# Cross attentions of a two-layer decoder: row-tiled score matmuls, another order of VectorE's work, weights laid out before the launch

### Which function is being tuned?

```python
def L0_xattn(h, ctx, wq, wk, wv, wo, rel_bias):      # no scale, a bias by relative position
    q, k, v = heads(h @ wq), heads(ctx @ wk), heads(ctx @ wv)
    w = softmax(einsum('bhtd,bhsd->bhts', q, k) + bias_of(rel_bias), axis=-1)
    return merge(einsum('bhts,bhsd->bhtd', w, v)) @ wo

def L1_xattn(h, ctx, side, wq_w, wk_w, wv_w, proj_w, proj_b):
    q, k, v = heads(h @ wq_w.T) * 0.25, heads(ctx @ wk_w.T), heads(ctx @ wv_w.T)
    w = softmax(einsum('bnhd,bmhd->bhnm', q, k) + side, axis=-1)   # side: 2 x 16 x 1024 x 64
    return merge(einsum('bhnm,bmhd->bnhd', w, v)) @ proj_w.T + proj_b

x = x + L0_xattn(layernorm(x), ctx, ...)
x = x + L0_ffn(layernorm(x), ...)      # 8 experts, the best 2 of each token
x = x + L1_xattn(layernorm(x), ctx, side, ...)
x = x + L1_ffn(layernorm(x), ...)      # self attention over 4 chosen heads of 64 channels
```

### What does the change do?

The scores are made by four matmuls of 64 channels (rows 0 to 63 and 64 to 127 of the array, each half to its own PSUM bank) by 256 columns; the key blocks are half as wide, and the columns of wq and wk are permuted so that each half of the channels holds 4 heads. In the first attention the bias by position is added in PSUM by two matmuls with the flipped identity for the first two tiles of each batch only, VectorE takes the maximum from PSUM and subtracts it itself. In the second VectorE adds the side input and takes the maximum, GpSimd subtracts it, and GpSimd also adds the projection's bias to x, which a matmul did. In both, GpSimd halves the row sums twice before VectorE reduces them, and VectorE does the statistics of tile t+4 and the addition to x behind the normalization. The context, the weights, the gate and b1 come from the host already transposed and laid out.

```diff
         ident = sb("ident", [P, P])
+        lane_mask = sb("lane_mask", [P, HL])                 # HL = HC // 2 = 4
-            sp.dma_start(ctx_sb, a["ctx_1024"].rearrange("b m d -> (b m) d")).then_inc(G["ctx_in"], 16)
-            for dst, n in ((wk[0], "wk"), (wv[0], "wv")):
-                sp.dma_start(dst, chunked(a["L0_xattn_" + n])).then_inc(G["kv0_in"], 16)
-            sp.dma_start(wq[0], chunked(a["L0_xattn_wq"])).then_inc(G["wq0_in"], 16)
+            sp.dma_start(ctxTs, a["laid_ctxTs"]).then_inc(G["ctx_in"], 16)
+            sp.dma_start(wkv[0], a["laid_wkv0"]).then_inc(G["kv0_in"], 16)
             sp.dma_start(X[:, 0:X_FIRST, :], x_v[:, 0:X_FIRST, :]).then_inc(G["x_in"], 16)
-            for i, n in enumerate(("wq_w", "wk_w", "wv_w", "proj_w")):
-                sp.dma_start(w_raw[:, i, :].rearrange("p (c n) -> p c n", c=KC), chunked(a["L1_xattn_" + n])).then_inc(G["w1_in"], 16)
+            sp.dma_start(wqo[0][:, :, :, :], a["laid_wqo0"]).then_inc(G["qo0_in"], 16)
+            sp.dma_start(wkv[1], a["laid_wkv1"]).then_inc(G["kv1_in"], 16)
...
 # GpSimd
+                def sums(t, r):
+                    pool.wait_ge(s["p"], base + t + 1)
+                    pool.tensor_tensor(half_sum, by_head(r)[:, :, 0:M // 2], by_head(r)[:, :, M // 2:M], ALU.add)\
+                        .then_inc(s["p_half"], 1)
+                    pool.wait_ge(s["p_half"], base + t + 1)
+                    if r >= 1:
+                        pool.wait_ge(s["p_sum"], base + t)
+                    pool.tensor_tensor(quarter_sum, half_sum[:, :, 0:M // 4], half_sum[:, :, M // 4:M // 2], ALU.add)\
+                        .then_inc(s["p_quarter"], 1)
+                def with_bias(t, r):
+                    pool.wait_ge(LN["h"], base + t + 1)
+                    pool.tensor_tensor(tile_of(t), tile_of(t), projb[:, :], ALU.add).then_inc(s["xb"], 1)
                 def body(t, r):
-                    if l == 0:
-                        ... # half_sum of tile t
-                    if r + 1 < NT:
-                        less_max(t + 1, r + 1)
                     if r + 3 < NT:
                         rstd(l, t + 3, r + 3)
+                    sums(t, r)
+                    if l == 1:
+                        if r + 1 < NT:
+                            less_max(t + 1, r + 1)
+                            with_bias(t + 1, r + 1)
 # VectorE
                 def scores(t, r):
                     dve.wait_ge(s["s_ps"], base + t + 1)
+                    scored = psS[:, r % 2, :].rearrange("p (h m) -> p h m", h=H)
+                    if l == 1:
+                        ... # as before: add bias[:, r % 2, :], then the maximum
+                        return
+                    dve.tensor_reduce(mx[:, r % 2, :], scored, AX, ALU.max).then_inc(s["s_max"], 1)
                     if r >= 2:
                         dve.wait_ge(s["pT_ps"], base + t - 1)
-                    ...
-                    dve.tensor_tensor(prob[:, r % 2, :], psS[:, r % 2, :], b, ALU.add).then_inc(s["s_bias"], 1)
-                    dve.wait_ge(s["s_bias"], base + t + 1)
-                    dve.tensor_reduce(mx[:, r % 2, :], prob[:, r % 2, :].rearrange("p (h m) -> p h m", h=H),
-                                      AX, ALU.max).then_inc(s["s_max"], 1)
+                    dve.wait_ge(s["s_max"], base + t + 1)
+                    dve.tensor_tensor(prob[:, r % 2, :].rearrange("p (h m) -> p h m", h=H), scored,
+                                      mx[:, r % 2, :].unsqueeze(2).to_broadcast([P, H, M]), ALU.subtract).then_inc(s["s_sub"], 1)
                 def body(t, r):
-                    if r >= 1:
-                        x_add(t - 1, r - 1)
-                    ... # l == 0: reduce half_sum; l == 1: reduce prob of tile t
+                    dve.wait_ge(s["p_quarter"], base + t + 1)
+                    dve.tensor_reduce(rsum[:, 0, :], quarter_sum, AX, ALU.add).then_inc(s["p_sum"], 1)
...
                     if r + 3 < NT:
                         norm(t + 3, r + 3)
+                    if r + 4 < NT:
+                        stats(t + 4, r + 4)
+                    if r >= 1:
+                        x_add(t - 1, r - 1)
                     if r + 2 < NT:
                         scores(t + 2, r + 2)
...
-                    if r + 4 < NT:
-                        stats(t + 4, r + 4)
-                    else:
+                    if r + 4 >= NT:
...
                 if l == 0:
+                    keys_values(0)
                     keys_values(1)
-                    dve.wait_ge(G["bias_ps"], 1)
-                    dve.tensor_copy(bias[:, 0:2, :], psS[:, :, :]).then_inc(G["bias01_set"], 1)
 # TensorE
-            ... # transposes of the context, and of the four weights of the second attention
                 def s_make(t, r):
+                    biased = l == 0 and r % TB < 2
+                    if r >= 2 and l == 0:
+                        pe.wait_ge(s["s_sub"], base + t - 1)
+                    elif r >= 2:
+                        pe.wait_ge(s["s_bias"], t - 1)
+                    if biased:
+                        for g in range(2):
+                            pe.matmul(psS[:, r % 2, g * 512:(g + 1) * 512], flip[:, :], bias[:, r % TB, g * 512:(g + 1) * 512],
+                                      start=True, stop=False)
                     pe.wait_ge(s["q"], base + t + 1)
-                    if r >= 2:
-                        pe.wait_ge(s["s_bias"], base + t - 1)
                     for c in range(KC):
-                        last = pe.matmul(psS[:, r % 2, c * HC * M:(c + 1) * HC * M], qT[:, r % 2, c, :],
-                                         kblk[l][:, c, r // TB, :], start=True, stop=True)
+                        for g in range(2):
+                            p0, o = g * P // 2, g * 512 + c * HL * M
+                            last = pe.matmul(psS[:, r % 2, o:o + HL * M], qT[p0:p0 + P // 2, r % 2, c, :],
+                                             kblk[l][p0:p0 + P // 2, c, r // TB, 0:HL * M],
+                                             start=not biased, stop=c == KC - 1 or not biased)
                     last.then_inc(s["s_ps"], 1)
                 def y_make(t, r):
-                    if l == 1:
-                        pe.matmul(psA[:, 0:D], ident[:, :], projb[:, :], start=True, stop=False)
...
                     if l == 1:
                         s_make(t, t)
                 if l == 0:
+                    pe.wait_ge(G["kv1_in"], 16)
+                    keys_values(1, psS[:, 1, :])
+                hT_make(2, 2)
+                if l == 0:
                     pe.wait_ge(G["bias_in"], 32)
-                    ... # flip the bias of both kinds into psS, wait for its copy
                     pe.wait_ge(L["kv_set"], 2)
                     for t in range(2):
                         s_make(t, t)
-                hT_make(2, 2)
```

More of the change, by code:

```diff
@@ L38 @@
 PAIRS = H // 2
+HL = HC // 2
 E, F, TOPK = 8, 1024, 2
@@ L167, in shaped @@
             return v
[L170 to L174, removed]
+        wkv = [cut(2, KC, D) for _ in range(2)]
+        wk, wv = [[w[:, i] for w in wkv] for i in range(2)]
+        ctxTs = cut((1 + B) * KC * P)
+        ctxT = ctxTs[:, 0:KC * P].rearrange("p (c n) -> p c n", c=KC)
+        ctxT2 = ctxTs[:, KC * P:(1 + B) * KC * P].rearrange("p (b c n) -> p b c n", b=B, c=KC)
         rel = cut(H)
@@ L183, in build @@
         probT = cut(H * M)
-        bias = cut(3, H * M)
+        bias = cut(2, H * M)
         qT = cut(2, KC, P)
@@ L190, in build @@
         half_sum = cut(H, M // 2)
+        quarter_sum = cut(H, M // 4)
         rsum = cut(2, H)
-        w_raw = prob[:, :, :].rearrange("p a (c n) -> p (a c) n", c=2)
-        wq = [sb(f"wq{l}", [P, KC, D])[:, :, :] for l in range(2)]
-        wo = [sb(f"wo{l}", [P, KC, D])[:, :, :] for l in range(2)]
+        wqo = [sb(f"wqo{l}", [P, 2, KC, D]) for l in range(2)]
+        wq, wo = [[w[:, i] for w in wqo] for i in range(2)]
         kblk = [sb(f"kblk{l}", [P, KC, B, HC * M]) for l in range(2)]
@@ L254, in build @@
         which = sb("which", [B, B, P])
-        names = """x_in x_rest_in kv0_in wq0_in wo0_in w1_in ctx_in rel_in hot_in rel_last_in projb_in bias_in
-            ident_set masks_set ones_set ctxT_ps ctxT_set ctxT2_set w1T_ps w1T_set relg_ps relg_set relg_out bias_ps bias01_set
-            bias2_set gateT_ps gateT_set out_done gate_in b1_in b2_in experts_lo_in experts_hi_in consts_set x_kept spare_kept x1_in x1_rest_in
+        names = """x_in x_rest_in kv0_in kv1_in qo0_in qo1_in ctx_in rel_in hot_in projb_in bias_in
+            ident_set masks_set lanes_set ones_set relg_ps relg_set relg_out
+            out_done gate_in b1_in b2_in experts_lo_in experts_hi_in consts_set x_kept spare_kept x1_in x1_rest_in
             y_added r_weight r_weightT_ps r_weightT weights_kept r_to_set
@@ L274, in build @@
         per_layer = """kv_ps kv_set
```

(136 more changed lines are left out.)

28 lines of the change are left out of this document (1 added, 27 removed).

### Where does the old version spend its time?

The page is one execution under the profiler, slowest core; times in us unless marked ns, Lnnn a source line. Parts: engine busy times, 40 slices in busy tenths (PEclk is TensorE's granted clock), DMA queues, the critical chain, the costliest instruction groups (busy, mean ns, idle before and its releaser), DMA issues.

```text
span 922.1 us, 17604 instructions
## 1 busy us (share of the span) xinstructions
PE 798.6 (87%) x5720; PEld 635.9 (69%) x5721; DVE 537.5 (58%) x1231; ACT 413.0 (45%) x857; POOL 306.2 (33%) x325
## 2 busy tenths in 40 slices
PE   6799978199999999999957988965879999999997
PEld 4466654088999999999954656642557777777775
DVE  3688873723333333333326787863567877878784
ACT  2255543033333333333312445424437777776764
POOL 2266631434455555455422433312311110101110
PEclk9899988589999999999997999966999999999998
DMA  8960008212222222222226455200520100000000
GB/s 237 372 227 1 1 2 289 89 29 35 34 34 34 40 40 34 35 34 35 38 50 152 95 156 129 73 1 1 136 58 13 24 16 19 18 18 17 17 23 12
DMA packets 80203, 61.57 MB, mean 67 GB/s; under 512 B 46377, under 2 KB 74817, under 8 KB 80033
## 3 DMA queue, kind: packets, MB, share of 16 engines
q1 hardware_dynamic: 67344, 44.43, 16.4%
q0 software_dynamic: 12576, 16.55, 10.6%
q10 hardware_dynamic: 240, 0.05, 0.0%
HBM read 43.14 MB, written 11.57 MB: 59 GB/s over the span
## 4 chain that ended last, share of the span: by engine, by line
PE 64%; DVE 12%; issue 9%; ACT 8%; DMA 4%; POOL 2%; DVEq 1%; ACTq 0%; SPq 0%; POOLq 0%
PE psS L1412 14%; PE psB L1428 13%; PE psP L1205 7%; PE psA L1263 4%; PE psB L1542 3%; PE psA L1288 3%; PE psS L1272 3%; PE psS L1498 3%; DVE q_lo_r L1129 2%; PE psA L1205 2%; DMA hn<-d_h,row_i 2%; ACT b_all L742 2%; ACT q_r L716 2%; DVE experts L913 2%; ACT kblk L748 2%
## 5 line engine op out<-in xcount | busy, mean ns | idle before, releaser
L1412 PE MATMUL psS<-hT,kblk 128*128 128x128 f32 x1248 | 148.2, 278 | 1.3 <-issue 0.9
L1412 PEld LDWEIGHTS psS<-hT,kblk 128*128 128x128 f32 x1248 | 144.7, 194 | 2.0 <-issue 1.1
L1428 PE MATMUL psB<-experts,hid 128*128 x624 | 141.2, 379 | 0.8 <-DVE y_sb L1057 0.8
L1428 PEld LDWEIGHTS psB<-experts,hid 128*128 128x128 f32 x624 | 115.6, 190 | 15.3 <-issue 1.2
L525 POOL DMA_INDIRECT d_x<-y_sb,carry x39 | 63.2, 1620 | 122.0 <-DVE y_sb L1061 122.0
L310 ACT COPY kblk<-experts 128x1024 f32 x39 | 40.8, 1046 | 125.9 <-PE psS L1412 121.1
L748 ACT COPY kblk<-psP 128x512 f32<-128x512 f32 x128 | 68.8, 589 | 57.4 <-PE psP L1205 57.0
L1175 DVE TENSOR_REDUCE experts<-psS 128x1 f32<-128x1024 f32 x64 | 78.4, 1224 | 26.7 <-PE psS L1498 25.0
L310 DVE COPY kblk<-experts 128x1024 f32 x39 | 27.8, 714 | 112.9 <-PE psS L1412 112.0
L468 POOL TENSOR_TENSOR experts<-experts 128x1024 f32<-128x1024 f32 x32 | 60.9, 1904 | 91.1 <-DVE experts L900 90.6
L1498 PE MATMUL psS<-keys_r,q_r 128*128 128x512 f32 x256 | 86.4, 431 | 2.5 <-ACT b_all L742 2.0
(11 more groups left out here) (230 smaller groups left out, 1375.6 us busy)
## 6 DMA issues: line engine op xcount, KB each, us to landing
experts<-L_ffn_w SPq DMA_DIRECT2D x16, 1024.0 KB, 12.3
experts<-fside_Bx16xSxS SPq DMA_DIRECT2D x16, 512.0 KB, 4.3
keys_r<-keys_r POOLq DMA_DIRECT2D x16, 256.0 KB, 4.2
d_h<-hid SPq DMA_DIRECT2D x8, 256.0 KB, 3.3
d_x<-X SPq DMA_DIRECT2D x8, 256.0 KB, 3.5
q_r<-q_lo_r POOLq DMA_DIRECT2D x32, 64.0 KB, 1.9
out<-X SPq DMA_DIRECT2D x16, 128.0 KB, 1.7
X<-x SPq DMA_DIRECT2D x1, 1536.0 KB, 8.3
```

The lines of the kernel that those rows point to most:

```text
L1412: last = pe.matmul(psS[:, r % 2, f * P:(f + 1) * P], w1_now[:, c, f * P:(f + 1) * P], hT[:, r % 2, c, :], start=c == 0, stop=c == KC - 1)
L1428: last = pe.matmul(psB[:, 0:D], hid_T[:, r % 2, f, :], experts[:, bass.ds(e, 1), o:o + D].rearrange("p o n -> p (o n)"), start=f == 0, sto ...
```

### How long did it take before?

| what | value |
|---|---|
| time, median of 3 runs | 920.85 us (919.43 to 922.58) |
| the profiled execution: its own time, its span | 923.83 us, 922.1 us |
| TensorE busy, whole span | 798.6 us (87%) |
| VectorE, ScalarE, GpSimd busy | 537.5, 413.0, 306.2 us |
| first attention, stretch 74 to 100 us: TensorE, VectorE, GpSimd busy | 25.57, 22.09, 15.97 us of 26 |
| second attention, stretch 520 to 560 us: TensorE, VectorE, GpSimd busy | 36.48, 30.96, 14.42 us of 40 |
| score matmuls of three tiles following each other in the first attention start at | 71.79, 77.85, 83.80 us |
| granted TensorE clock in both stretches | 1.00 |

### What happened to the run time?

| | before | changed |
|---|---|---|
| time, median | 920.14 us (918.76 to 922.58, 4 runs) | 883.62 us (881.28 to 884.50, 4 runs) |
| profiled execution: time, span | 923.83, 922.1 us | 882.75, 881.0 us |
| TensorE, VectorE, GpSimd busy | 798.6, 537.5, 306.2 us | 760.1, 524.3, 333.5 us |

A forecast was written before the change was run, and what follows sets the result against it. It took TensorE to bound the first attention and a 7.03 us ring the second, with VectorE and GpSimd the limits after. Savings of 6, 15 and 8 us (start) summed to 29 us, so 891.5 us, range 874 to 907 us.

The forecast's parts named there:

- the three places of the gain: Forecast gains in the first attention (6 us), the second attention (15 us) and the start (8 us).
- the three savings: Second attention 15 us, start 8 us, first attention 6 us; sum 29 us.
- the engine named as the new limit: VectorE in the first attention, about 5.5 us a tile; GpSimd in the second, 6.1 us with gaps.
- TensorE is its limit, and the row tiling shortens it: First attention before the change: TensorE busy for 25.57 of 26 us, a tile 6.0 us; halves run at once shorten it.
- the two halves of the rows run at once: Score matmuls, 1.9 us a tile: if both row halves overlap, about 0.9 us of that goes.
- VectorE becomes the limit there: First attention: about 5.5 us a tile, 0.5 us x 16 less some 2 us for biased tiles, so 6 us saved.
- the 2 us forecast: First attention: some 2 us taken off the saving for the bias matmuls of tiles 8 and 9.
- Start: 8 us forecast: Start: bias flip (4.25 us), its copy (2.30 us) and weight transposes leave the chain, bias arrives later; 8 us saved.
- its ring: Second attention: row sum, normalization, TensorE's transposes to projection, addition to x before the next row sum; 7.03 us a tile.
- GpSimd takes over there: Second attention: GpSimd becomes the limit, about 5.6 us of work, 6.1 with gaps; saves 0.95 us x 16, 15 us.
- Its work was over-estimated: GpSimd, second attention: subtraction 1.90, first halving 1.27, second halving and projection's bias 0.95 each, standard deviation 0.55, about 5.6 us.

### Why the prediction held, and where its terms were off

The prediction was 891.5 us with a range of 874 to 907; 883.62 us was measured. The direction, the three places of the gain and the second attention as the largest of them came out right. Each of the three savings was too small (15, 8 and 6 us forecast, 23.4, 9.6 and 10.2 measured in the traces), and the engine named as the new limit was wrong in both attentions; that the time still lay in the range is owed to the range's width more than to the terms.

- **First attention: TensorE is its limit, and the row tiling shortens it. Right.** With full-row scores put back alone the kernel took 897.7 us, and the first attention 87.9 instead of 79.7 us. That the two halves of the rows run at once was shown: the scores of a tile fell from 1.72 to 1.06 us, 0.66 us less where about 0.9 was forecast. The Trainium skill, TensorEngine Tiling (Array Packing), section Overview, gives up to 2x where the small dimension is at most 64; this trace shows 1.6x.
- **VectorE becomes the limit there, at 5.5 us a tile, 6 us saved. The step that failed.** TensorE stayed the limit, at 5.24 us, busy for 98% and, but for 0.13 us, alone on the chain of waits; VectorE reached 93%, by estimate 4.85 us a tile (14.81 of 16 us, times 5.24). 10.2 us were saved, although the two biased tiles in mid-stream cost 1.72 us more each, 3.4 us and not the 2 us forecast.
- **Start: 8 us forecast, 9.6 measured.** The weight transposes, the bias flip's own step and its copy left the chain. The bias did not hold the start; the second attention's keys and values on VectorE did. The size is uncertain: in five other kernels with the same start the first addition to x came between 37.55 and 40.90 us, against 38.09 here.
- **Second attention, the largest part: its ring was read rightly.** Row sum, normalization, TensorE and the addition to x formed a ring of 7.03 us a tile. The order of VectorE's work opens it: with the addition to x put back ahead of the row sum, the kernel took 892.1 us, 8.5 more, with no engine full and 6.53 us a tile. So of some 1.25 us that a tile lost the order gave 0.74; the other changes (shorter row sum, no bias matmul, tiled scores) gave about 0.5 without it. The ring with the addition put back is a near relative of the old one: its longest path stays on VectorE up to the context product, with TensorE's transposes and queries 0.3 to 0.5 us shorter.
- **GpSimd takes over there, at 6.1 us a tile, 15 us saved. The step that failed.** Its work was over-estimated: the second halving measured 0.74 and the projection's bias 0.78 us, not 0.95 each, and its five operations come to 5.24 us a tile, not 5.6. VectorE is the fullest engine, at 5.79 us and 95% busy, and the second attention saved 23.4 us. When VectorE's normalization alone was made shorter, with GpSimd's work unchanged, the tile fell to 5.38 us, so the amount of GpSimd's work had not been the limit. With GpSimd freed of both halvings and VectorE given the whole row sum, GpSimd's work fell from 35.8 to 20.2 us of 40 and the tile took 6.13 us, in the one execution traced; the time itself (883.4 us, two executions near 879 and two near 887) didn't tell.
- **Not seen: GpSimd holds VectorE up.** VectorE's normalization takes 1.15 us, not 0.33 to 0.41, because it stands still until GpSimd's subtraction of 1.90 us ends. In a form of the instruction that ran through inside the subtraction it took 0.50 us, the tile 5.38 instead of 5.79 us, and the second attention 3.9 us less. The Trainium skill, SBUF — State Buffer, section Who interferes with whom, has VectorE's tensor_scalar and GpSimd contend for a shared port pair, the later one blocked for the whole instruction of the other, and exempts the form that writes its accumulator; both traces agree. So GpSimd does slow the tile, but by when its subtraction ends and not, as forecast, by how much it has to do.
- **Not seen: what the early statistics are worth.** With VectorE's statistics alone put back behind the context product, the kernel took 916.8 us, nearly the 920 of before. GpSimd then takes the standard deviation ahead of its halvings, and waits about 3.45 us for it each time; the granted clock of TensorE fell to 0.87 there, which is part of the loss. In the kernel before GpSimd did it behind the subtraction and had no halvings there, so this 33 us is not a part of the gain; it is what the new order on GpSimd would cost without the new order on VectorE. With both the statistics and the addition to x put back it took 914.7 us: the place of the addition counts only once the statistics are early.

The main cause of the measured outcome is therefore the second attention, 23.4 of the 41.1 us between the traces, where reordering and spreading the work turned a ring of 7.03 us into a nearly full VectorE at 5.79 us; row-tiled scores on a full TensorE (8.2 of the first attention's 10.2 us) and the shorter start (9.6 us) make the rest. Within the second attention the place of the addition to x is the largest part shown: putting it back alone costs 10.4 us there. The full-row scores cost 2.9 there, the row sum 5.0 in its one trace, which the times don't bear out; such parts need not add up. Moving the projection's bias off TensorE, and the parts of the start, were not tried alone.

### What carries over to other kernels?

When operations move between two in-order queues, write down for each first wait in a queue what stands behind it: one late operand ahead of the halvings cost 33 us here. A ring shows as no engine full; look at its order as well as at the length of its operations: here the order gave 0.74 us a tile, all the rest about 0.5 without it. Where an operation lasts several times longer than the same operation elsewhere in the trace, look at what the other engines run at that moment before counting it as work.

### What did the runs show of the hardware?

- A VectorE instruction held up by GpSimd is recorded as busy, not idle: in the changed kernel 1.02 to 1.35 us for a normalization of 0.33 to 0.41 us. A part of VectorE's 95% is thus waiting, by estimate some 0.75 of 5.79 us a tile (1.15 less about 0.4).
- Two row tiles of 64 channels by 256 columns, float32, gave 1.6 times the rate of full-row matmuls on the same work (1.72 to 1.06 us).
- With TensorE idle for 3.03 us ahead of a tile's transposes (addition and statistics put back), the eight query matmuls soon after took 1.91 us, at a granted clock of 0.50 (1.2 GHz); a tile later, at 1.00 (2.4 GHz), they took 1.14 us. The mean of that stretch was 0.86; with TensorE busy for 87%, as changed, it was 1.00.
